# Attention's weights loaded and prepared during the sort, and two banks of counts ahead of the last split

## The chip, the cores and the metric

The kernel runs on one core of a Trainium2 chip. The metric is the device time of one execution in microseconds (us). Three runs of the kernel before gave 3803.45, 3803.49 and 3811.44 us; the median is 3803.49.

The engines are called by their names in the profile: PE (TensorE, the matrix products), DVE (VectorE), ACT (ScalarE), POOL (GpSimd) and SP (SyncE, which here only issues DMA transfers).

## What is computed

The reference has three parts, each added to the running value h, and the kernel computes them as one program:

```python
h = tokenizer(x)                       # 128 samples: 3 x (layer norm, convolution, relu), layer norm, res @ out_w + out_b
h = h + attention(layernorm(h))        # 8 heads: one local, seven linear; then an MLP of 256
h = h + experts(layernorm(h), edges)   # graph attention over 262144 edges + 16384 self loops picks
                                       # 2 of 4 experts for each node; each expert is a 64 -> 128 -> 64 MLP
```

The graph attention needs a softmax over the incoming edges of every node, so the edges are sorted by destination. That sort depends on the edge list alone and runs on VectorE beside the tokenizer.

## The kernel before

The program is a row of four stages (functions): `tokenizer_and_sort`, `attention`, `graph`, `mix_experts`. Each stage is a block in which every engine has its own instruction list, written out by hand; the order within an engine is the order of the code, and semaphores (`wait_ge`, `then_inc`) are the only ties between engines. A stage ends with barriers of all engines and the clearing of its semaphores (`release`, L56 to L60), so the next stage starts on every engine only when the last one has arrived.

**Tokenizer and sort.** 128 samples are worked off in 16 groups of 8. For each group and each of the three convolutions, ACT sums and normalises, POOL works out the statistics and applies gain and shift (`gain` L562, `shift` L568, or L571 for the output), DVE splits the result into an upper part and a rest (`split_layer`, L192 and L194), and PE multiplies both parts (L389). Between these splits DVE runs the bitonic sort of the keys (`stage`, L221 and L226). After every fourth pass of the sort, `between` calls the next split; there are 48 splits. At the end of the sort, when only the last split is still open, the kernel finds for each of 16384 nodes how many blocks of 64 sorted edges lie below it. This is done in eight banks of 16 columns (`rank` on DVE, L325, and on PE, L410): DVE writes four tiles `rows_not_above` (L306), two buffers in turn, PE multiplies them (L420), and DVE compares, sums and adds (L333, L335, L337). `EARLY_BANKS` of the eight stand ahead of the last split on DVE and ahead of the last convolution on PE, the others after them. The result is `block_of` (L345). The last group's output is stored by ACT (L440), and ACT waits for the store before the barrier.

SP issues at the start four pieces of the convolutions' weights, the edges and a few constants (L351 to L358), and later the exchanges of the sort.

**Attention.** At its head SP issues fourteen transfers for the weights (L733 to L740), and only then the first groups of the tokenizer's result (`fetch`, L744). DVE takes node numbers out of the keys (L1155, L1157, L1159), clears a tile of 2048 columns (L1160), waits for all weights (L1161) and prepares them (L1164 to L1180): it scales two weights with the norms' gains, and fills `w_node`. PE then makes ten small products (L794 to L797) for the biases, DVE copies them to SBUF (L1183 to L1185), and `bias_sb` (L1187) lets PE and ACT start with the first group. POOL clears four tiles of `w_2` (L1060), waits for the same weights (L1061), and then issues `look_up(26)` (L1074): one indirect DMA each, which fetches for 128 nodes the block of sorted keys named by `block_of`. 12 more follow in every step, spread between POOL's arithmetic of that step; in step 0 six of them come before its first `pow` (L1123), and `nA` (L1136) comes after that. From here the stage runs over 16 groups in steps, each of which works on three groups at once.

**Graph and mix.** The graph stage reads the edges' source rows with indirect DMAs and products, and scans over the edges of each partition on DVE; five of its tiles (`pre`, `e`, `X`, `RW`, `wv`) have 2560 columns together. The last stage mixes the experts' outputs.

Of the kernel before, what the change touches and what calls it, by code (L numbers as in the profile page):

```python
# [5 lines left out]
F32 = mybir.dt.float32  # L6
# [4 lines left out]
ALU = mybir.AluOpType  # L11
ACT = mybir.ActivationFunctionType
AX = mybir.AxisListType
# [7 lines left out]
LAT = 64  # L21
# [20 lines left out]
EARLY_BANKS = 4  # L42
# [60 lines left out]
def tokenizer_and_sort(nc, d, keys, block_of, blocks_below):  # L103
# [8 lines left out]
    ctx = ExitStack()  # L112
    with ctx:
# [38 lines left out]
        counted = n.sb("samples_counted", [128, BANK])  # L152
        c1 = n.ps("conv1_out", [128, D, GB * J])
# [30 lines left out]
        def _(dve):  # L184
# [15 lines left out]

            def between():
# [67 lines left out]
            cur[0] = 1  # L269
            for level in range(1, LOG_E + 1):  # L270
# [77 lines left out]
        def _(sp):  # L348
# [9 lines left out]
            sp.dma_start(ramp[:, :], d["c_ramp"]).then_inc(S("rank_in"), 16)  # L358

# [19 lines left out]
        def _(pe):  # L379
# [25 lines left out]
            for s in range(0, LOOP0):  # L405
                step(s, s % 2, True, s >= 1, s >= 2)
            with pe.Fori(0, PAIRS) as i:
                for par in range(2):
                    step(2 * i + (LOOP0 + par), par, True, True, True)
# [107 lines left out]
        def _(pool):  # L517
# [12 lines left out]
            pool.wait_ge(S("pool_in"), 96)  # L530

# [72 lines left out]
def attention(nc, d, planes, ordered, srci, ranks):  # L604
# [4 lines left out]
    with ctx:  # L609
# [3 lines left out]
        ident = n.sb("ident", [128, 128])  # L613
        headmask = n.sb("headmask", [128, 128])
        w_out = n.sb("w_out", [128, LAT])
        w_qkv = n.sb("w_qkv", [128, 2, 128])
        w_qkv_g = n.sb("w_qkv_g", [128, 2, 128])
        w_proj = n.sb("w_proj", [128, 128])
        w_1 = n.sb("w_mlp1", [128, 256])
        w_1g = n.sb("w_mlp1_g", [128, 256])  # L620
        w_2 = n.sb("w_mlp2_halves", [128, 2, 2, 128])
        w_gat = n.sb("w_gat", [128, 16])
        w_att = n.sb("w_att", [128, 2, 16])
        w_node = n.sb("w_node", [128, 2, 24])
        att_tmp = n.sb("att_tmp", [128, 2, 16])
        cols = n.sb("norm_cols", [128, 7])
        out_b = n.sb("out_b", [128, LAT])
        proj_b = n.sb("proj_b", [128, LAT])
        mlpT = n.sb("mlp_outT", [128, PC])
        qkv_b = n.sb("qkv_bias", [128, 2, 128])  # L630
        qk_bc = n.sb("qk_bias_cols", [128, 2])
        hid_b = n.sb("hidden_bias", [128, 2])
        shift1 = n.sb("shift1_wide", [128, 128])
# [96 lines left out]
        def _(sp):  # L730
            for t, name in ((ident, "c_ident"), (headmask, "c_headmask"), (w_out, "out_w"), (w_proj, "w_proj"),
                            (w_1, "w_mlp1"), (w_gat, "w_gat"), (cols, "norm_cols")):
                sp.dma_start(t[:, :], d[name]).then_inc(S("w_in"), 16)  # L733
            for i in range(2):
                sp.dma_start(w_2[:, :, i, LAT * i:LAT * (i + 1)], d["w_mlp2"]).then_inc(S("w_in"), 16)
            sp.dma_start(w_qkv[:, :, :], d["w_qkv"]).then_inc(S("w_in"), 16)
            for t, name in ((out_b, "out_b"), (proj_b, "proj_b")):
                sp.dma_start(t[:, :], d[name].partition_broadcast(128)).then_inc(S("w_in"), 16)
            for k in range(2):
                sp.dma_start(w_att[:, k, :], d[f"att{k}"].partition_broadcast(128)).then_inc(S("w_in"), 16)  # L740

# [45 lines left out]
        def _(pe):  # L787
            mm, tr = nc.tensor.matmul, nc.tensor.transpose
            one = dict(start=True, stop=True)
            pe.wait_ge(S("w_in"), 16 * 14)  # L790
            pe.wait_ge(S("w_ready"), 1)

            for k in range(2):
                mm(B7[:, 128 * k:128 * k + 128], shift1[:, :], w_qkv[:, k, :], **one)  # L794
                mm(B7[:, 256 + k:257 + k], w_qkv[:, k, :], cols[:, 1:2], **one)
            for m in range(2):
                last = mm(B6[:, m:m + 1], w_1[0:LAT, 128 * m:128 * (m + 1)], cols[0:LAT, 3:4], **one)  # L797
            last.then_inc(S("bias_ps"), 1)
            pe.wait_ge(S("bias_sb"), 1)

# [175 lines left out]
        def _(act):  # L976
            copy = lambda o, i: act.activation(o, i, ACT.Copy)
            act.wait_ge(S("bias_sb"), 1)
# [75 lines left out]
        def _(pool):  # L1054
# [3 lines left out]
            for i in range(2):  # L1058
                for m in range(2):
                    pool.memset(w_2[:, m, i, LAT * (1 - i):LAT * (2 - i)], 0.0).then_inc(S("pool_ready"), 1)  # L1060
            pool.wait_ge(S("w_in"), 16 * 14)  # L1061
            pool.wait_ge(S("pool_ready"), 6)
# [90 lines left out]
        def _(dve):  # L1153
# [7 lines left out]
            dve.wait_ge(S("w_in"), 16 * 14)  # L1161
            dve.wait_ge(S("pool_ready"), 6)

            v.tensor_scalar(w_qkv_g[:, :, :], w_qkv[:, :, :], cols[:, 0:1], None, ALU.mult).then_inc(S("prep"), 1)  # L1164
            v.tensor_scalar(w_1g[:, :], w_1[:, :], cols[:, 2:3], None, ALU.mult).then_inc(S("prep"), 1)
            v.tensor_copy(shift1[:, :], cols[:, 1:2].broadcast_to([128, 128])).then_inc(S("prep"), 1)
            v.memset(w_node[:, :, :].rearrange("p i c -> p (i c)"), 0.0).then_inc(S("cleared"), 1)
# [191 lines left out]
CW = 64  # L1359
# [887 lines left out]
```

## Time and profile before

| | |
|---|---|
| median of three runs | 3803.49 us |
| profiled execution's own time | 3808.4 us |
| its span | 3806.5 us |
| mean granted clock of PE | 0.892 |
| tokenizer and sort | 0 to 1109 us |
| attention | 1109 to about 1820 us |
| graph and mix | to the end |

```profile
## 1 busy us (share of the span) xinstructions
PE 3064.5 (81%) x13746; PEld 2372.4 (62%) x13746; DVE 2559.7 (67%) x5178; ACT 1925.2 (51%) x5472; POOL 2655.9 (70%) x2356
## 2 busy tenths in 40 slices
PE   5899989898755777886699999999999999998000
PEld 4677767676544545654577777777777777777000
DVE  5798686767743555554456777787777777777367
ACT  3666666566413444544355555555555555554012
POOL 3577777777437765776677777777777777777474
PEclk9999999899856888887899999999999999999555
```

The first part gives each engine's busy time over the whole span. The second cuts the span into 40 slices of 95 us; a digit is the busy share in tenths, and PEclk the granted clock in tenths. The twelfth slice (1047 to 1142 us) holds the end of the tokenizer stage and the start of attention: every engine is less busy there than in the slice ahead of it. Of the page's list of DMA issues one line matters here:

```profile
scratch_res<-normed ACTq DMA_DIRECT2D x16, 512.0 KB, 2.7
```

It is the tokenizer's store: sixteen times, 512 KB each, 2.7 us from issue to landing.

### The profile page before, as it was taken

To read this page: it belongs to the slowest core of one execution; us is meant where nothing else is said; L and a number is where in the kernel's file an instruction comes from. 1 tells how busy PE (TensorE), PEld (TensorE's weight loads), DVE (VectorE), ACT (ScalarE), POOL (GpSimd) and SP (SyncE) were. 2 spreads that over 40 slices of the span, in tenths; PEclk is the share of its full clock that TensorE was granted. 3 is DMA by queue.
4 is the path that set the end of the run, shared out by engine and by line. 5 is a ranking of instruction groups with operands and counts; after the bars stand their busy time and mean duration, and the time that the engine had idled before them with its cause. 6 is when DMAs were issued, how large, how long until landed. Compare 5 with 4: busy or idle time off the path is not lost. (4 is left out here: it accounts for less than half of the span.)

```text
span 3806.5 us, 43902 instructions
## 1 busy us (share of the span) xinstructions
PE 3064.5 (81%) x13746; PEld 2372.4 (62%) x13746; DVE 2559.7 (67%) x5178; ACT 1925.2 (51%) x5472; POOL 2655.9 (70%) x2356
## 2 busy tenths in 40 slices
PE   5899989898755777886699999999999999998000
PEld 4677767676544545654577777777777777777000
DVE  5798686767743555554456777787777777777367
ACT  3666666566413444544355555555555555554012
POOL 3577777777437765776677777777777777777474
PEclk9999999899856888887899999999999999999555
DMA  2000000011121211210222333323333233331633
GB/s 95 9 23 20 22 27 15 21 32 29 39 85 39 40 39 33 34 26 17 76 55 53 83 84 80 84 69 80 76 84 83 66 83 85 84 82 36 147 105 75
DMA packets 176063, 220.37 MB, mean 58 GB/s; under 512 B 112467, under 2 KB 142610, under 8 KB 167922
## 3 DMA queue, kind: packets, MB, share of 16 engines
q10 hardware_dynamic: 23184, 121.65, 9.1%
q1 hardware_dynamic: 99106, 76.64, 7.4%
q0 software_dynamic: 53568, 19.73, 5.5%
q8 instruction: 82, 1.34, 0.1%
q14 instruction: 123, 1.01, 0.1%
HBM read 128.40 MB, written 71.06 MB: 52 GB/s over the span
## 5 line engine op out<-in xcount | busy, mean ns | idle before, releaser
L1526 POOL DMA_INDIRECT gathered<-scratch_node_src,gather_index x1280 | 1253.9, 980 | 404.9 <-issue 389.8
L1588 PE MATMUL rows_ps<-table_plane,window_hot 128*128 128x512 f32 x6144 | 1484.2, 400 | 29.8 <-ACT quarter_rows L1693 22.5
L1588 PEld LDWEIGHTS rows_ps<-table_plane,window_hot 128*128 128x128 f32 x6144 | 1151.1, 189 | 357.8 <-issue 62.8
L389 PE MATMUL conv_out<-conv_in,w_conv 128*128 128x512 f32 x3600 | 900.7, 413 | 152.9 <-DVE conv_in L194 98.7
L389 PEld LDWEIGHTS conv_out<-conv_in,w_conv 128*128 128x128 f32 x3600 | 703.2, 196 | 349.6 <-issue 127.0
L1640 ACT ACTIVATE near_squared<-source_rows,window_rows 128x256 f32<-128x256 f32 x768 | 348.4, 502 | 457.6 <-PE rows_ps L1588 455.7
L1774 DVE TENSOR_SCALAR window_hot<-source_rows,window_rows 128x256 fp32r<-128x256 f32 x768 | 250.8, 368 | 300.8 <-PE rows_ps L1588 298.7
L1789 DVE COPY_PREDICATED rows_ps<-window_bits,rows_ps 128x512 f32<-128x512 int32 (+1 forms) x768 | 427.6, 557 | 17.9 <-PE rows_ps L1588 4.7
L226 DVE TENSOR_TENSOR keys<-keys 128x1024 f32<-128x1024 f32 x232 | 335.5, 1487 | 40.4 <-DMA keys<-keys 37.5
L1643 ACT ACTIVATE window_hot<-near_squared,one_column 128x512 fp32r<-128x512 f32 x384 | 277.8, 723 | 12.5
L480 ACT ACTIVATE relu<-relu,stat 128x128 f32<-128x128 f32 (+1 forms) x384 | 158.5, 503 | 169.2 <-POOL stat L551 169.2
L1693 ACT ACTIVATE quarter_rows<-rows_ps 128x256 f32<-128x256 f32 x384 | 146.7, 382 | 157.2 <-DVE rows_ps L1789 147.1
L221 DVE TENSOR_TENSOR keys<-keys 128x512 f32<-128x512 f32 x220 | 189.5, 922 | 1.4
L562 POOL TENSOR_TENSOR relu<-relu,ln_gain 128x1024 f32<-128x1024 f32 (+1 forms) x48 | 144.9, 3020 | 65.2 <-ACT relu L480 64.6
L471 ACT ACTIVATE act_dump<-relu,stat 128x128 bf16<-128x128 f32 (+1 forms) x384 | 155.4, 408 | 48.2 <-POOL stat L539 48.2
L2153 POOL DMA_INDIRECT segment_rows<-scratch_edge_state,end_index x128 | 140.4, 1097 | 38.7 <-issue 38.2
L1074 POOL DMA_INDIRECT edge_blocks<-scratch_sorted_keys,block_of_node x128 | 130.6, 1021 | 44.1 <-issue 33.6
L549 POOL TENSOR_TENSOR stat<-stat,minus_half 128x8 f32<-128x8 f32 x64 | 136.3, 2130 | 5.0
L1871 DVE TENSOR_TENSOR_SCAN state<-rescale_and_weight,state,weighted 128x64 f32<-128x64 f32 x512 | 139.5, 356 | 0.1
L545 POOL TENSOR_TENSOR stat<-stat,inverse_width 128x8 f32<-128x8 f32 x64 | 37.3, 583 | 146.3 <-ACT act_dump L471 146.0
L1653 ACT ACTIVATE expert_hidden<-expert_hidden_ps,b_expert 128x512 f32<-128x512 f32 x128 | 81.0, 684 | 114.2 <-PE expert_hidden_ps L1567 114.1
L1804 DVE COPY_PREDICATED quarter_rows<-window_bits,quarter_rows 128x768 f32<-128x768 int32 (+2 forms) x192 | 129.1, 672 | 4.8 <-ACT quarter_rows L1693 0.4
(336 smaller groups left out, 4380.9 us busy)
## 6 DMA issues: line engine op xcount, KB each, us to landing
source_rows<-scratch_src_rows ACTq DMA_DIRECT2D x32, 1536.0 KB, 7.6
scratch_edge_state<-state ACTq DMA_DIRECT2D x32, 768.0 KB
gathered<-scratch_node_src,gather_index POOLq DMA_INDIRECT x1280
scratch_expert_out<-expert_out ACTq DMA_DIRECT2D x16, 1024.0 KB, 3.9
ring<-gathered SPq DMA_DIRECT2D x32, 400.0 KB, 2.9
x_raw<-in_x_dram ACTq DMA_DIRECT2D x16, 768.0 KB, 4.2
scratch_res<-normed ACTq DMA_DIRECT2D x16, 512.0 KB, 2.7
res_group<-scratch_res SPq DMA_DIRECT2D x16, 512.0 KB
```

The costliest lines, as they stand in the source:

```text
L221: did(nc.vector.tensor_tensor(b[:, up, h], a[:, up, 0], a[:, up, 1], ALU.min if up == h else ALU.max))
L226: did(nc.vector.tensor_tensor(b[:, h], a[:, 0], a[:, 1], ALU.max if h else ALU.min))
L389: m = nc.tensor.matmul(out[:, bank, :].rearrange("p (b j) -> p b j", j=J), wt(a), src[par][:, b, :, dd, kh:kh + J], start=(i == 0 and q == ...
L471: o = act.activation(dump[k][:, b, :], src[:, b, :], ACT.Square, bias=stat[k][:, 1, b:b + 1], accum_out=stat[k][:, 2, b:b + 1])
L480: o = act.activation(src[:, b, :], src[:, b, :], ACT.Identity, scale=stat[k][:, 4, b:b + 1], bias=stat[k][:, 5, b:b + 1])
L1526: pool.indirect_dma_start(stage[par][:, f, :], None, d["node_src"], off(ap=idx[par][:, f:f + 1], axis=0))\
L1588: m = mm(gps[b % 2][:, t, :], pick_hot[b % 2][:, k, 128 * t:128 * t + 128], planes[plane][:, k, :, :].rearrange("p h c -> p (h c)"), start ...
L1640: m = act.activation(near[b % 2][:, k, :], src_row[c % 2][:, 128 * BT * b:128 * BT * (b + 1)], ACT.Square, bias=lo_of[:, 1, 2 + k:3 + k])
L1643: act.activation(pick_hot[b % 2][:, 2:4, :], near[b % 2][:, :, :], ACT.Relu, scale=-1.0, bias=one_col[:, :]).then_inc(S("hot_near"), 1)
L1693: act.activation(quarter[:, BT * b:BT * (b + 1), :], gps[b % 2][:, :, 0:128], ACT.Copy).then_inc(S("quarter"), 1)
L1774: m = v.tensor_scalar(pick_hot[b % 2][:, k, :], row_of, lo_of[:, 0, k:k + 1], None, ALU.is_equal)
L1789: v.copy_predicated(rows[:, :, 0:w], mask, rows[:, :, w:2 * w]).then_inc(S("halved"), 1)
```

## The change

Nothing is computed differently. Three things are moved:

- The weights' tiles, twenty of them, become slices of one buffer of 2635 columns, `weights_then_scans`, which is allocated ahead of the tokenizer stage. The fourteen transfers that fill them are issued by SP in the tokenizer stage, behind the constants. DVE's preparation (`weights_ready`) stands behind the preparation of the keys and ahead of the first pass of the sort; PE's ten products stand behind its step 3 and ahead of its loop; DVE takes over their sums (`weight_sums`) behind split 18, which is group 7 of the first convolution. POOL's four clears stand ahead of its first sum. The attention stage has none of this, and neither PE nor ACT waits for `bias_sb`.
- The graph stage's five tiles `pre`, `e`, `X`, `RW` and `wv` become slices of the same buffer.
- `EARLY_BANKS` is 2 and not 4.

```diff
-EARLY_BANKS = 4
+EARLY_BANKS = 2
+def views(shared, shapes):
+    at, found = 0, []
+    for shape in shapes:
+        wide = math.prod(shape)
+        flat = shared[:, at:at + wide]
+        found.append(flat if len(shape) == 1 else flat.rearrange("p (a b) -> p a b", b=shape[1]) if len(shape) == 2
+                     else flat.rearrange("p (a b c) -> p a b c", b=shape[1], c=shape[2]))
+        at += wide
+    return found
+WEIGHT_SHAPES = ((128,), (128,), (LAT,), (2, 128), (2, 128), (128,), (256,), (256,), (2, 2, 128), (16,), (2, 16), (2, 24), (2, 16), (7,), (LAT,), (LAT,), (2, 128), (2,), (2,), (128,))
...
+            def weights_ready():
+                v = nc.vector
+                dve.wait_ge(S("w_in"), 16 * 14)
+                v.tensor_scalar(w_qkv_g[:, :, :], w_qkv[:, :, :], cols[:, 0:1], None, ALU.mult).then_inc(S("prep"), 1)
...
+            def weight_sums():
+                v = nc.vector
+                dve.wait_ge(S("bias_ps"), 1)
+                v.tensor_copy(qkv_b[:, :, :].rearrange("p k c -> p (k c)"), prep_ps[:, 0:256]).then_inc(S("prep"), 1)
+                v.tensor_copy(qk_bc[:, :], prep_ps[:, 256:258]).then_inc(S("prep"), 1)
+                v.tensor_tensor(hid_b[:, :], prep_ps[:, 258:260], hid_b[:, :], ALU.add).then_inc(S("prep"), 1)
             def between():
...
                     split_layer(*splits[at])
+                    if at == 18:
+                        weight_sums()
...
             cur[0] = 1
+            weights_ready()
             for level in range(1, LOG_E + 1):
...
             sp.dma_start(ramp[:, :], d["c_ramp"]).then_inc(S("rank_in"), 16)
+            for t, name in ((ident, "c_ident"), (headmask, "c_headmask"), (w_out, "out_w"), (w_proj, "w_proj"),
+                            (w_1, "w_mlp1"), (w_gat, "w_gat"), (cols, "norm_cols")):
+                sp.dma_start(t[:, :], d[name]).then_inc(S("w_in"), 16)
...
             for s in range(0, LOOP0):
                 step(s, s % 2, True, s >= 1, s >= 2)
+            mm, one = nc.tensor.matmul, dict(start=True, stop=True)
+            pe.wait_ge(S("w_ready"), 1)
+            for k in range(2):
+                mm(prep_ps[:, 128 * k:128 * k + 128], shift1[:, :], w_qkv[:, k, :], **one)
...
+            for i in range(2):
+                for m in range(2):
+                    pool.memset(w_2[:, m, i, LAT * (1 - i):LAT * (2 - i)], 0.0).then_inc(S("w_halves"), 1)
...
-            pool.wait_ge(S("w_in"), 16 * 14)
-            pool.wait_ge(S("pool_ready"), 6)
+            pool.wait_ge(S("pool_ready"), 2)
...
-        pre = n.sb("score_sum", [128, HEADS, CW])
-        e = n.sb("score", [128, HEADS, CW])
-        X = n.sb("exponents", [128, 2 * HEADS, CW])
-        RW = n.sb("rescale_and_weight", [128, 2 * HEADS, CW])
-        wv = n.sb("weighted", [128, 16, CW])
+        pre, e, X, RW, wv = views(shared, ((HEADS, CW), (HEADS, CW), (2 * HEADS, CW), (2 * HEADS, CW), (16, CW)))
```

## Rows read from the trace of the kernel before

**Rows 1.** Busy times by stretch: stretch, length, then busy us (instructions) per engine.

```profile
1109.00:1127.00 18.00, 2.78 (x12) 2.71 (x12) 8.80 (x20) 0.00 (x0) 6.63 (x11) 0.50 0.57 200
```

**Rows 2.** Timeline of VectorE: start, duration, line, operation, count, idle time before.

```profile
1053.68 0.17 DVE L337 TENSOR_TENSOR blocks_below<-samples_counted,conv_out 128x16 f32<-128x16 f32 x1
1053.77 6.43 DVE L306 TENSOR_SCALAR rows_not_above<-ramp,last_destination 128x512 fp32r<-128x512 f32 x4
...
1085.71 0.93 DVE L306 TENSOR_SCALAR rows_not_above<-ramp,last_destination 128x512 fp32r<-128x512 f32 x2 [17.79 <-PE conv_out L420]
...
1089.20 0.17 DVE L337 TENSOR_TENSOR blocks_below<-samples_counted,conv_out 128x16 f32<-128x16 f32 x1
...
1093.56 0.17 DVE L337 TENSOR_TENSOR blocks_below<-samples_counted,conv_out 128x16 f32<-128x16 f32 x1
...
1102.09 0.29 DVE L345 CAST block_of_node<-blocks_below 128x128 uint32<-128x128 f32 x1
```

**Rows 3.** Timeline of GpSimd at the end of the tokenizer stage.

```profile
1052.16 2.40 POOL L568 TENSOR_TENSOR relu<-relu,ln_shift 128x1024 f32<-128x1024 f32 x1
...
1099.95 2.34 POOL L562 TENSOR_TENSOR relu<-relu,ln_gain 128x1024 f32<-128x1024 f32 x1 [3.30 <-ACT relu L480]
1102.37 2.34 POOL L571 TENSOR_TENSOR normed<-relu,ln_shift 128x1024 f32<-128x1024 f32 x1
```

**Rows 4.** Timeline of all engines where the attention stage starts.

```profile
1104.74 0.34 ACTq L440 DMA_DIRECT2D scratch_res<-normed  x1
1109.16 0.35 SPq L733 DMA_DIRECT2D ident<-in_c_ident_dram  x1
...
1109.21 0.52 POOL L1057 MEMSET qsoft<- 128x512 f32 x1
1109.21 1.60 DVE L1155 TENSOR_SCALAR keys<-keys 128x2048 int32<-128x2048 int32 x1 [6.83 <-PEq L60]
...
1113.84 1.76 DVE L1160 MEMSET zero_rows<- 128x2048 f32 x1 [0.37 <-issue]
...
1116.52 0.91 SPq L744 DMA_DIRECT2D res_group<-scratch_res  x2
...
1120.86 0.35 DVE L1164 TENSOR_SCALAR w_qkv_g<-w_qkv,norm_cols 128x256 f32<-128x256 f32 x1 [5.25 <-DMA w_att<-in_att_dram]
1121.11 1.10 POOL L1074 DMA_INDIRECT edge_blocks<-scratch_sorted_keys,block_of_node  x1 [9.99 <-DMA w_att<-in_att_dram]
...
1123.28 0.19 DVE L1180 COPY hidden_bias<-norm_cols 128x2 f32<-128x2 f32 x1
```

**Rows 5.** Waits of PE in the attention stage: total, times, longest.

```profile
PE bank L944 <- POOL nA L1136: 33.6, 1, 33.6
```

**Rows 6.** Timeline of VectorE and GpSimd, at two places where they meet.

```profile
390.06 2.87 DVE L192 CAST conv_in<-relu 128x1024 fp32r<-128x1024 f32 x1 [5.79 <-POOL relu L568]
392.96 3.31 DVE L194 TENSOR_TENSOR conv_in<-relu,conv_in 128x1024 fp32r<-128x1024 f32 x1
...
1286.42 1.74 POOL L1074 DMA_INDIRECT edge_blocks<-scratch_sorted_keys,block_of_node  x1 [0.16 <-issue]
...
1286.82 1.22 DVE L1318 CAST edge_blocks<-destinations 128x2048 f32<-128x2048 int32 x1
```

**Rows 7.** Timelines of SP, VectorE and PE in the sort.

```profile
24.69 0.47 SPq L358 DMA_DIRECT2D ramp<-in_c_ramp_dram  x1
...
61.79 0.96 DVE L192 CAST conv_in<-x_raw 128x1536 fp32r<-128x1536 f32 x1 [6.93 <-POOL x_raw L568]
...
241.37 55.56 PE L389 MATMUL conv_out<-conv_in,w_conv 128*128 128x512 f32 x225 [5.28 <-DVE conv_in L194]
...
451.94 2.86 DVE L192 CAST conv_in<-relu 128x1024 fp32r<-128x1024 f32 x1 [4.77 <-POOL relu L568]
```

**Rows 8.** Timeline of PE: the last convolution.

```profile
1068.02 17.30 PE L389 MATMUL conv_out<-conv_in,w_conv 128*128 128x512 f32 x60 [3.99 <-issue]
```

**Rows 9.** GpSimd's add of proj_b: count, duration min/median/max ns, first and last start.

```profile
L1146 POOL TENSOR_TENSOR u_plus_bias<-u_plus_bias,proj_b x16: 1263/1268/1273, 1171.5 to 1740.0; 128x512 f32<-128x512 f32 x16
```

More of the change, by code:

```diff
@@ L1 @@
+import math
 import numpy as np
@@ L152, in tokenizer_and_sort @@
         counted = n.sb("samples_counted", [128, BANK])
+        ident, headmask, w_out, w_qkv, w_qkv_g, w_proj, w_1, w_1g, w_2, w_gat, w_att, w_node, att_tmp, cols, out_b, proj_b, qkv_b, qk_bc, hid_b, shift1 = weights
+        prep_ps = n.ps("weight_sums", [128, 512])
         c1 = n.ps("conv1_out", [128, D, GB * J])
@@ L358, in _ @@
             sp.dma_start(ramp[:, :], d["c_ramp"]).then_inc(S("rank_in"), 16)
+            for t, name in ((ident, "c_ident"), (headmask, "c_headmask"), (w_out, "out_w"), (w_proj, "w_proj"),
+                            (w_1, "w_mlp1"), (w_gat, "w_gat"), (cols, "norm_cols")):
+                sp.dma_start(t[:, :], d[name]).then_inc(S("w_in"), 16)
+            for i in range(2):
+                sp.dma_start(w_2[:, :, i, LAT * i:LAT * (i + 1)], d["w_mlp2"]).then_inc(S("w_in"), 16)
+            sp.dma_start(w_qkv[:, :, :], d["w_qkv"]).then_inc(S("w_in"), 16)
+            for t, name in ((out_b, "out_b"), (proj_b, "proj_b")):
+                sp.dma_start(t[:, :], d[name].partition_broadcast(128)).then_inc(S("w_in"), 16)
+            for k in range(2):
+                sp.dma_start(w_att[:, k, :], d[f"att{k}"].partition_broadcast(128)).then_inc(S("w_in"), 16)
             for done, src, bits in exchanges:
@@ L406, in _ @@
                 step(s, s % 2, True, s >= 1, s >= 2)
+            mm, one = nc.tensor.matmul, dict(start=True, stop=True)
+            pe.wait_ge(S("w_ready"), 1)
+            for k in range(2):
+                mm(prep_ps[:, 128 * k:128 * k + 128], shift1[:, :], w_qkv[:, k, :], **one)
+                mm(prep_ps[:, 256 + k:257 + k], w_qkv[:, k, :], cols[:, 1:2], **one)
+            for m in range(2):
+                last = mm(prep_ps[:, 258 + m:259 + m], w_1[0:LAT, 128 * m:128 * (m + 1)], cols[0:LAT, 3:4], **one)
+            last.then_inc(S("bias_ps"), 1)
             with pe.Fori(0, PAIRS) as i:
@@ L530, in _ @@
             pool.wait_ge(S("pool_in"), 96)
+            for i in range(2):
+                for m in range(2):
+                    pool.memset(w_2[:, m, i, LAT * (1 - i):LAT * (2 - i)], 0.0).then_inc(S("w_halves"), 1)
             def mean(k, g, par):
@@ L601, in gathers_until, with attention @@
     return 0 if step < 0 else min(B, GATHERS[0] + GATHERS[1] * (step + 1))
-def attention(nc, d, planes, ordered, srci, ranks):
+def attention(nc, d, planes, ordered, srci, ranks, weights):
     ctx = ExitStack()
@@ L612, in attention @@
         P2, PC = GB // 2, GB // 2 * 128
[L613 to L628, printed above, removed]
+        ident, headmask, w_out, w_qkv, w_qkv_g, w_proj, w_1, w_1g, w_2, w_gat, w_att, w_node, att_tmp, cols, out_b, proj_b, qkv_b, qk_bc, hid_b, shift1 = weights
         mlpT = n.sb("mlp_outT", [128, PC])
[L630 to L633, printed above, removed]
         con = n.sb("minus_one_half", [128, 1, GB])
@@ L730, in _ @@
         def _(sp):
[L731 to L740, printed above, removed]
             def fetch(g, par):
@@ L2177, in program @@
             blocks_below = ctx.enter_context(nc.sbuf_tensor("blocks_below", [128, B], F32))
-            cur = tokenizer_and_sort(nc, d, keys, block_of, blocks_below)
+            shared = ctx.enter_context(nc.sbuf_tensor("weights_then_scans", [128, sum(math.prod(w) for w in WEIGHT_SHAPES)], F32))
+            weights = views(shared, WEIGHT_SHAPES)
+            cur = tokenizer_and_sort(nc, d, keys, block_of, blocks_below, weights)
             planes = [ctx.enter_context(nc.sbuf_tensor(f"table_plane{i}", [128, KS, HS, 16], F32R)) for i in range(2)]
```

62 lines of the change are left out of this document (19 added, 43 removed).

## The prediction, made before the result was known

> **What bounds the kernel now.** I read the stages first, in the busy times by stretch: from 1109 to 1127 us PE works for 2.78 of 18 us and ACT not at all [rows 1]; it is the seam at which the attention stage starts. Second, the timeline of every engine round that seam, since each stage ends in a barrier of all engines and whatever arrives last sets the next stage's start. VectorE's block_of ends at 1102.38 [rows 2], GpSimd's last add at 1104.71 [rows 3], and ACT issues the last store at 1104.74 [rows 4]. The attention stage's first instruction stands at 1109.16, 4.42 after that; the page's list of DMA issues has 2.7 from issue to landing for this store, so the barrier itself takes about 1.7. Third, who is late once the stage runs. VectorE waits until 1120.86 for w_att, the last of the weights, GpSimd starts its look-ups at 1121.11, and the prepared weights are there at 1123.47 [rows 4]. But then PE waits 33.6 us, in one piece, for GpSimd's nA [rows 5]: GpSimd has 26 look-ups ahead of its first arithmetic and six more before its first pow, one every 1.25 or so. So the attention stage starts at the pace of GpSimd's look-ups, not of PE. All later work waits in a chain behind that stage and through further barriers; a shift of its start is a shift of the end.
>
> **The weights' loading.** Fourteen transfers and the preparation leave the head of the attention stage. What counts is GpSimd: it waited for those transfers with everything behind it. Of its clears the two that stay end at 1109.73 [rows 4], the four of w_2 go. The first look-up then stands some 0.7 after the stage's start, instead of 1121.11 - 1109.16 = 11.95: 11.25 earlier. VectorE's and PE's chains gain more (the res groups were issued at 1116.52, behind the weights, and are now first in SP's queue), but both wait for GpSimd anyway, 33.6 before and a few us longer after.
>
> Against it: the look-ups are now issued while VectorE runs its four operations over 2048 columns, from 1109.21 to 1115.60 [rows 4], which were over before. One look-up of before shows what that does: issued at 1286.42, it took 1.74, and ended at 1288.16, 0.12 behind the 2048-column cast beside it (1286.82 + 1.22 = 1288.04) [rows 6]; look-ups by themselves come every 1.25. Laid out on that model, the look-ups start 0.7, 2.1, 3.45 and 4.7 after the stage's start, beside operations that end at 1.65, 3.05, 4.3 and 6.44. The first three are hardly later than without them, the fourth ends at 6.55 instead of 5.65; with small change from the others I take 1.0. Bounds: 0, and 5.7, if GpSimd got nothing done until 1115.60 (6.44 - 0.7). The gain is 11.25 - 1.0 = **10.2**, between 5.5 and 11.25.
>
> The look-up that ended 0.12 behind the cast is what the Trainium skill describes (SBUF — State Buffer, Who interferes with whom): VectorE and GpSimd share a port pair under an exclusive lock, and the second to ask waits until the first is through. Another section of that page (A bandwidth-pool intuition that's wrong) has a GpSimd-issued DMA of 620 ns take 3100 beside a copy; at 2.5 us more on each of four look-ups the gain would be an estimated 1 us instead of 10, so this is a rule that speaks against the change, and the trace shows only 0.8 for it.
>
> **What is added to the sort stage.** SP issues the fourteen transfers behind ramp, from 25.2 [rows 7]; they took 7.4 to issue before (1109.16 to 1116.52) and were there 4.4 after the last [rows 4], so I expect them landed by 37. The exchange transfers queued behind them on SP come hundreds of us later. VectorE comes to the wait only after its key preparation, about 42.9, and spends 2.61 there (1120.86 to 1123.47 [rows 4]). Behind it stand four passes and then the second split, which waited 6.93 for GpSimd until 61.79 [rows 7]: hidden, 4.3 of the wait are left. The three sums behind split 18 (about 421) are at most 1.0 together, by 0.35 for a multiply of 256 columns [rows 4]; the split at 451.94 behind them waited 4.77 [rows 7]: hidden. They don't wait for PE, which is past that point by then. PE's small products took 2.78 at the lower clock [rows 1]; they fall in the 5.28 for which PE waits ahead of the step at 241.37 [rows 7]: hidden. GpSimd's four clears stand ahead of its first sum, for which it waits on ACT anyway. If the covers failed, VectorE's part would cost 3.6. I take 0, bounds 0 and 3.6; no gain, since no work leaves this stage.
>
> **Two banks instead of four ahead of the last split.** Before, VectorE had bank 1 done at 1053.85 [rows 2], banks 2 and 3 came next, then the split, and PE's last convolution ran from 1068.02 for 17.30 to 1085.32 [rows 8]. Now the split follows bank 1. It waits for GpSimd's shift, which ends at 1054.56 [rows 3], 0.7 later, and at once GpSimd goes on with gain and shift of the other group, a pair as wide as that at 1099.95, which took 4.8 [rows 3]. A split that starts right behind such a shift took 2.87 + 3.31 at 390.06, one of seven like it [rows 6]. So the split ends near 1060.75, the convolution starts at 1060.85, 7.2 earlier, and ends at 1078.15.
>
> The store's side of the barrier moves by these 7.2 and would let the attention stage start at 1102.0. VectorE's side does not. It waited 17.79 during the convolution [rows 2] and waits again, because bank 2's products now stand behind it on PE. Then it has six banks to do instead of four. The first ended 4.05 behind the convolution (1089.37), the next 4.36 later (1093.56 against 1089.20), and block_of ended 17.06 behind it [rows 2]. With two more banks: 17.06 + 8.72 = 25.8. Besides, GpSimd's pair at 14.6 to 19.4 behind the convolution [rows 3], which before met only the end of VectorE's work there, now meets rows_not_above operations. Four of these took 6.43 beside such a pair [rows 2], more than a whole bank with nothing beside it; following the order through, with each blocked until the pair's operation ends, I get 2.4, between 0 and 4.8 (the pair's length). VectorE ends at 1078.15 + 25.8 + 2.4 = 1106.35, and the barrier's 1.7 put the attention stage at 1108.05: **1.1** earlier. VectorE takes the store's place as the last to arrive, and most of the 7.2 is lost. Bounds: the pair costs 4.8, and the stage starts 1.3 later than before; or the split is done at full speed, in 2.0, with the convolution from 1056.6, which gives 5.4, and 7.8 if the pair costs nothing.
>
> **The sum.** 10.2 + 1.1 + 0 = 11.3 us. The profiled execution took 3808.4 (span 3806.5) and would take 3797.1; the median of the runs, 3803.49, is 4.9 below the profiled one, and I carry that over: **3792.2 us**. The outer bounds are gains of 11.25 + 7.8 = 19 and 5.5 - 1.3 - 3.6 = 0.6.
>
> **Rivals.** *A, the seam takes most of it back.* VectorE's wide operations starve the look-ups (5.5 instead of 10.2), and the six banks end no earlier than the store did (0): 3798.0. For it: a look-up of 1.74, and 6.43 for four small operations. Against: that look-up was held for one operation, not for several in a row. *B, the split is not disturbed:* 10.2 + 5.4 = 15.6, 3787.9. Against: the seven splits; for it: this one waits only 0.7, so little has to shift. *C, slower.* The weights' tiles become slices of one buffer, and those behind the 7-column norm_cols begin at an odd multiple of four bytes, proj_b among them. GpSimd reads proj_b in 16 adds of 1.27 in the attention stage [rows 9], where others wait for it. At half speed these cost 16 x 1.27 = 20.3, and the time is 3812.5; it decides from 0.7 per add, where the gain of 11.3 is gone. No row has such an operand on GpSimd, for or against. *D, nothing changes,* because something other than weights bounds the attention stage's start: 3803.5. PE's 33.6 for GpSimd, which itself waited for the weights, speaks against it.
>
> **How the numbers follow.** The forecast (gain 8 to 14) has 0.62, A 0.16, B 0.10, C 0.07, D 0.05. 0.2% is 7.6 us, about what can be told from no change. Faster by more are the forecast and B: 0.72. Within it A and D: 0.21. Slower C: 0.07. The range takes in A and B and leaves out C and D: 3785.5 to 3800.5.
>
> **What would show it.** Right: the first look-up less than 1 us after the stage's start and the fourth near 1.8; PE's wait for nA above 33.6; VectorE's block_of behind the last store; the last convolution from about 1061; the second split still at 61.8. Wrong: a convolution from about 1057 (B); look-ups with gaps until 6 us after the start (A); adds of proj_b above 1.27 (C); a sort that ends later, with the last split's bank 1 behind 1054 (the covers failed).

## The result, and the profile after

The changed kernel took 3795.02 us (median of 22 runs) beside 3804.52 for the kernel before (22 runs on the same chip): 9.5 us less, ratio 0.9978 with a 95% interval from 0.9969 to 0.9988. That is a gain of 4.6 to 11.8 us, against a forecast gain of 11.3. The profiled execution took 3798.5 with a span of 3796.7 (before: 3808.4 and 3806.5), at a mean granted clock of 0.893 (0.892). Of all runs told of below one was slow, a run of weights_only that took 4201.74 us at a granted clock of 0.71, and its ratio leaves that run out.

First the end of the tokenizer stage in the trace of after: timelines of VectorE, GpSimd, PE and ACT (start, duration, engine and line, operation, idle time before it and what ended that). Lines from L210 to L645 are those that stood between L192 and L571 before.

```profile
1038.88 0.19 DVE L346 TENSOR_SCALAR sample_keys<-keys 128x32 int32<-128x32 int32 x1
...
1054.26 2.34 POOL L642 TENSOR_TENSOR relu<-relu,ln_shift 128x1024 f32<-128x1024 f32 x1
1056.63 2.81 DVE L210 CAST conv_in<-relu 128x1024 fp32r<-128x1024 f32 x1 [3.44 <-POOL relu L642]
...
1059.47 3.24 DVE L212 TENSOR_TENSOR conv_in<-relu,conv_in 128x1024 fp32r<-128x1024 f32 x1
...
1062.82 16.60 PE L451 MATMUL conv_out<-conv_in,w_conv 128*128 128x512 f32 x60 [11.65 <-issue]
...
1091.65 0.17 DVE L389 TENSOR_TENSOR blocks_below<-samples_counted,conv_out 128x16 f32<-128x16 f32 x1
...
1096.37 2.40 POOL L645 TENSOR_TENSOR normed<-relu,ln_shift 128x1024 f32<-128x1024 f32 x1
...
1097.89 0.17 DVE L389 TENSOR_TENSOR blocks_below<-samples_counted,conv_out 128x16 f32<-128x16 f32 x1
...
1107.01 0.23 DVE L397 CAST block_of_node<-blocks_below 128x128 uint32<-128x128 f32 x1
```

The split is slow (2.81 + 3.24), as it was at 390.06 [rows 6]; the last convolution starts at 1062.82 instead of 1068.02 and takes 16.60 instead of 17.30 [rows 8]. GpSimd's last add ends at 1098.77 instead of at 1104.71 [rows 3], and the store behind it is issued at 1098.80 instead of 1104.74 [rows 4]. VectorE has six banks behind the convolution; two of them, from 1091.65 to 1097.89 and from there to 1102.84 (its last operation, the same L389), meet GpSimd's pair and take 6.24 and 4.95 where one by itself takes 4.36 [rows 2]. Its block_of ends at 1107.24 and is now what the barrier waits for.

Then the seam (the end of one stage and the start of the next), the first look-ups and GpSimd's first pow in the same trace:

```profile
1108.90 1.60 DVE L1183 TENSOR_SCALAR keys<-keys 128x2048 int32<-128x2048 int32 x1 [1.66 <-PEq L61]
1109.71 2.18 POOL L1102 DMA_INDIRECT edge_blocks<-scratch_sorted_keys,block_of_node  x1 [0.29 <-POOL qsoft L1089]
...
1110.53 1.23 DVE L1185 TENSOR_SCALAR destinations<-keys 128x2048 int32<-128x2048 int32 x1
...
1111.79 1.23 DVE L1187 CAST edge_blocks<-destinations 128x2048 f32<-128x2048 int32 x1
...
1112.19 1.66 POOL L1102 DMA_INDIRECT edge_blocks<-scratch_sorted_keys,block_of_node  x1 [0.30 <-issue]
...
1113.39 1.76 DVE L1188 MEMSET zero_rows<- 128x2048 f32 x1 [0.38 <-issue]
1114.16 0.94 POOL L1102 DMA_INDIRECT edge_blocks<-scratch_sorted_keys,block_of_node  x1 [0.30 <-issue]
1115.40 0.94 POOL L1102 DMA_INDIRECT edge_blocks<-scratch_sorted_keys,block_of_node  x1 [0.30 <-issue]
...
1151.62 1.67 POOL L1151 TENSOR_TENSOR statA<-statA,minus_one_half 128x8 f32<-128x8 f32 x1
```

The fourth look-up and GpSimd's first pow, the operation on statA, stood as follows before; they are compared further down:

```profile
1125.03 0.94 POOL L1074 DMA_INDIRECT edge_blocks<-scratch_sorted_keys,block_of_node  x1 [0.30 <-issue]
...
1162.00 1.68 POOL L1123 TENSOR_TENSOR statA<-statA,minus_one_half 128x8 f32<-128x8 f32 x1
```

VectorE stood idle for 1.66 ahead of the new stage, where it was idle for 6.83 before [rows 4]: it arrives last. The first look-up is issued 0.81 behind VectorE's first operation of the stage; before it was issued 11.90 behind it (1121.11 and 1109.21) [rows 4]. In the 18 us from 1108, PE is busy for 5.64 (in rows 1, a stretch one us later of before, 2.78) and GpSimd for 13.51 (6.63), which this row of the busy times by stretch shows (stretch, length, PE, PE's weight loads, VectorE, ACT, GpSimd, clock, DMA share, GB/s):

```profile
1108.00:1126.00 18.00, 5.64 (x24) 5.06 (x24) 9.01 (x11) 1.65 (x2) 13.51 (x14) 0.50 0.80 292
```

The waits of PE (total, times, longest) and GpSimd's add of proj_b (count, shortest, median and longest ns) answer [rows 5] and [rows 9]:

```profile
PE bank L977 <- POOL nA L1164: 37.8, 1, 37.8
```

```profile
L1174 POOL TENSOR_TENSOR u_plus_bias<-u_plus_bias,weights_then_scans x16: 1271/1274/1282, 1161.1 to 1729.5; 128x512 f32<-128x512 f32 x16
```

PE is ready earlier and waits longer for GpSimd's nA, 37.8 against 33.6 (38.2 in the second execution, told of in the next section). The adds take 1.274 us against 1.268.

Last, what was added to the sort, on VectorE:

```profile
42.91 0.35 DVE L224 TENSOR_SCALAR weights_then_scans<-weights_then_scans 128x256 f32<-128x256 f32 x1
...
45.30 18.55 DVE L272 TENSOR_TENSOR keys<-keys 128x512 f32<-128x512 f32 x16
63.77 0.95 DVE L210 CAST conv_in<-x_raw 128x1536 fp32r<-128x1536 f32 x1
```

The preparation runs without a wait for a transfer (the next operation, at 45.30, is the sort's), from 42.91 to 45.39, 2.48 us in all. PE's products stand at 236.02 in the same trace, and PE still waits 4.44 for VectorE behind them, until 241.94.

### The profile page after: what moved, and what is told of

It reads as the page before. It is cut to its first block and busy times, and to the rows that moved or that the text cites. A ratio compares the mean times of both kernels' runs of the same rounds, so it can differ in the third digit from the quotient of the medians.

```text
span 3796.7 us, 43896 instructions
## 1 busy us (share of the span) xinstructions
PE 3064.6 (81%) x13746; PEld 2372.5 (62%) x13746; DVE 2560.1 (67%) x5177; ACT 1925.0 (51%) x5472; POOL 2657.8 (70%) x2356
## 5 line engine op out<-in xcount | busy, mean ns | idle before, releaser
L277 DVE TENSOR_TENSOR keys<-keys 128x1024 f32<-128x1024 f32 x232 | 331.5, 1469 | 40.7 <-DMA keys<-keys 37.8
L1869 DVE TENSOR_TENSOR_SCAN state<-weights_then_scans,state 128x64 f32<-128x64 f32 x640 | 170.5, 354 | 0.1
L2151 POOL DMA_INDIRECT segment_rows<-scratch_edge_state,end_index x128 | 140.6, 1098 | 38.7 <-issue 38.2
L1102 POOL DMA_INDIRECT edge_blocks<-scratch_sorted_keys,block_of_node x128 | 131.6, 1028 | 34.4 <-issue 33.9
```

The costliest lines, as they stand in the source:

```text
L277: did(nc.vector.tensor_tensor(b[:, h], a[:, 0], a[:, 1], ALU.max if h else ALU.min))
L1869: m = v.tensor_tensor_scan(st[par][:, :, k], RW[:, h, :], src, st[1 - par][:, CW - 1, k:k + 1], ALU.mult, ALU.add)
L2151: pool.indirect_dma_start(seg[:, b, :], None, d["edge_state"], bass.IndirectOffsetOnAxis(ap=end_i[:, b:b + 1], axis=0))\
```

## Reading two traces of one program first

The two traces' seams lie 0.31 us apart (1109.21 and 1108.90), while the forecast for the banks was 1.1. To know what such a difference is worth, the changed kernel was run once more, unchanged.

> The kernel after, unchanged, beside the others of this call. It shows what two executions of one program differ by. Theory: the seam between tokenizer and attention comes out as before (last convolution 22 to 25 us behind the end of the sort, fourth look-up 6.5 behind the stage's start), the end of the sort moves by 1 or 2 us either way, and attention's steps differ from those of the first trace by 1 to 3 us in several places, so that the graph stage starts up to 15 us away from its time in the first trace. Rival (the drift of +1.3 us in the sort is the price of the preparation of the weights there): the sort ends at 1038.9 again, 1.3 later than before. Ratio to the kernel before 0.9978, as it was.

Measured: 3793.96 us median (12 runs), ratio 0.9976 [0.9964, 0.9988]. Three numbers were read from every trace of this study: the end of the sort (first operation on sample_keys), the stage's start (first 2048-column operation of VectorE, for wide_later GpSimd's clear of qsoft), and the start of the first pow of attention, on statA, which has the look-ups before it.

| kernel | early banks | sort ends | stage start behind it | first pow behind stage start | attention's last table_group behind the first |
|---|---|---|---|---|---|
| before | 4 | 1037.61 | 71.60 | 52.79 | 566.4 |
| weights_only | 4 | 1037.59 | 71.76 | 43.71 | 576.7 |
| banks_only | 2 | 1038.02 | 69.93 | 52.69 | 573.5 |
| after | 2 | 1038.88 | 70.02 | 42.72 | 566.4 |
| after_again | 2 | 1038.16 | 70.04 | 43.23 | 559.9 |
| wide_later | 2 | 1037.65 | 69.77 | 42.72 | 573.4 |
| numbers_early | 2 | 1037.43 | 69.46 | 42.17 | 573.2 |
| more_wide | 2 | 1037.23 | 69.48 | 45.48 | 566.5 |
| three_banks | 3 | 1036.70 | 67.65 | 43.14 | 556.3 |
| three_numbers | 3 | 1038.31 | 67.62 | 42.54 | 562.9 |

The sort's end moves by 0.7 between two executions of the same program, and without any order: the two kernels without the preparation end it at 1037.61 and 1038.02, the eight with it between 1036.70 and 1038.88, at 1037.74 in the mean. So the rival that names a price of 1.3 in the sort falls, and no cost of the preparation can be told from that scatter. The last column is the same work in all ten kernels (the first step's copy to the sixteenth's) and lies between 556 and 577 us; after and after_again, one program, differ by 6.5 there. A single trace's span thus says little about a gain of 10 us; the two middle columns, which are differences within one trace over a short stretch, repeat to some 0.5 us. All that follows is read from them.

## The two parts, each alone

```diff
 # banks_only: the kernel before, with
-EARLY_BANKS = 4
+EARLY_BANKS = 2
```

> The kernel before with EARLY_BANKS 2 and nothing else. Theory (whatever arrives last at the barrier decides): the sort ends at 1037.6 as before, the last convolution starts near 1060.9 instead of 1068.0, block_of is made at about 1106 behind the last store, and the attention stage starts at 1107.5 to 1108, 1.2 to 1.7 us earlier; the time falls by as much, too little to be told from none. Rival (the convolution's start decides): the stage starts 7 earlier, and the time falls by 7.

Measured: 3804.34 us (12 runs), ratio 0.9985 [0.9973, 0.9998]; the kernel before, run beside it, 3806.45.

```diff
 # weights_only: the kernel after, with
-EARLY_BANKS = 2
+EARLY_BANKS = 4
```

> The changed kernel with EARLY_BANKS 4. Theory: all but about 1.5 us of the gain is the weights'. The sort ends 1.3 us later than in the kernel before, the attention stage starts at about 1110.3, its first look-up 0.85 after that, its fourth 6.5 after (15.9 in the kernel before); the span is 8 us shorter than before. Rival (the gain needs the banks too, since the stage's start binds): less than 4 us shorter.

Measured: 3798.33 us (11 runs), ratio 0.9972 [0.9959, 0.9984]. Two expected numbers missed: the sort ended at 1037.59 and not 1.3 later, and the profiled span, 3806.2, was 0.3 below that of before and not 8; in this one execution the last column of the table, 576.7, is 10.3 above that of before, which hides the gain. The seam in the trace of weights_only, ACT and VectorE:

```profile
1104.87 0.34 ACTq L511 DMA_DIRECT2D scratch_res<-normed  x1
1109.35 1.60 DVE L1183 TENSOR_SCALAR keys<-keys 128x2048 int32<-128x2048 int32 x1 [6.84 <-PEq L61]
```

and of banks_only:

```profile
1097.88 0.34 ACTq L440 DMA_DIRECT2D scratch_res<-normed  x1
1107.95 1.60 DVE L1155 TENSOR_SCALAR keys<-keys 128x2048 int32<-128x2048 int32 x1 [1.63 <-PEq L60]
```

Near the start of the sort, banks_only, which has no preparation there, reads as follows (its second split comes without a wait):

```profile
43.17 18.58 DVE L221 TENSOR_TENSOR keys<-keys 128x512 f32<-128x512 f32 x16
61.67 0.95 DVE L192 CAST conv_in<-x_raw 128x1536 fp32r<-128x1536 f32 x1
```

With four early banks the store is last at the barrier (VectorE idle for 6.84), with two VectorE is (1.63). To within 1 us the parts don't disturb each other. The weights shorten "first pow behind stage start" from 52.79 to 43.71, by 9.1, and from 52.69 in banks_only to 42.72 and 43.23 in after, by 10.0 and 9.5. The banks shorten the column before it from 71.60 and 71.76 to between 69.46 and 70.04, mean 69.8: 1.9. From the end of the sort to the first pow, before needs 124.39, after 112.74 and after_again 113.27: 11.65 and 11.12 less. The intervals of the timed ratios of the two parts overlap, so the timing by itself would not have told their shares; the traces do.

## What holds the first look-ups

The first two look-ups took 2.18 and 1.66 where the prediction had 1.1 and 1.05 for them (its layout starts the second 1.4 behind the first). Either VectorE's operations over 2048 columns hold them, or they are slow because they are the first. wide_later keeps VectorE from these operations until the look-ups of block_in0 have landed.

```diff
 # wide_later: the kernel after, ahead of VectorE's first 2048-column operation
+            dve.wait_ge(S("block_in0"), 16 * BATCH)
```

> The changed kernel, but VectorE waits for the first eight look-ups ahead of its four operations over 2048 columns. Theory (a look-up is held by the operations beside it): the first two look-ups take 1.1 and 0.94 instead of 2.18 and 1.66, the fourth starts 4.7 after the stage's start instead of 6.55, and one or two look-ups behind the eighth take about 1 us more each; the total differs by under 1 us from the changed kernel. Rival (a stage's first look-ups are slow by themselves, or because of the res transfers): the first two still take about 2.2 and 1.7.

Measured: 3795.6 us (11 runs), ratio 0.9968 [0.9957, 0.9979]. Its trace, GpSimd and VectorE:

```profile
1108.23 1.10 POOL L1102 DMA_INDIRECT edge_blocks<-scratch_sorted_keys,block_of_node  x1 [0.29 <-POOL qsoft L1089]
...
1119.63 1.26 DVE L1184 TENSOR_SCALAR keys<-keys 128x2048 int32<-128x2048 int32 x1 [13.88 <-DMA edge_blocks<-scratch_sorted_keys,block_of_node]
1119.64 1.38 POOL L1102 DMA_INDIRECT edge_blocks<-scratch_sorted_keys,block_of_node  x1 [0.30 <-issue]
...
1121.32 2.22 POOL L1102 DMA_INDIRECT edge_blocks<-scratch_sorted_keys,block_of_node  x1 [0.30 <-issue]
```

The first look-up now takes 1.10 and the second, at 1109.63, 0.96, and the slow ones (1.38, 2.22) stand eleven us later, beside the moved operations. The hold belongs to those operations. The slow look-ups end at 1121.02 and 1123.54, 0.13 behind the end of the first operation and 0.12 behind that of the third, which ran from 1122.19 for 1.23 (the second ran from 1120.93 for 1.23): the first of them, begun within 0.01 of an operation's start, was held over that operation alone, the second over two. The first pow doesn't come earlier for it (42.72 behind the stage's start, as in after), because the look-ups behind are held instead.

How long one is held was asked with more of the same operations, more_wide:

```diff
 # more_wide: the kernel after, ahead of VectorE's first 2048-column operation
+            v.tensor_scalar(srci, ordered, NODES - 1, None, ALU.bitwise_and).then_inc(S("again"), 1)
+            dve.wait_ge(S("again"), 1)
+            (three more, each waiting for the one before it)
```

> Four more copies of the first 2048-column operation stand ahead of it at the start of the attention stage, each behind the one before it. Their results are the same. VectorE then has seven such operations in a row (after: three) ahead of the clear, some 1.25 to 1.6 us each, 9 to 10.5 us in all. Look-ups of after began 0.86 behind the stage's first VectorE operation and took 2.18, 1.66, 0.94, 0.94. Theory (a look-up gives way to the wide operations as long as they follow one another, and gets in between two of them only at every second one): the look-ups of this stretch take 2.2 to 2.8 each, three or four of them fall beside the seven operations, the fourth starts 9 to 10 us behind the stage's start (after: 6.5), and each ends about 0.1 behind the end of an operation. Rival 1 (a look-up is held for one operation only): 1.2 to 1.6 each, the fourth starts near 6 as in after. Rival 2 (held until the row of operations is over): the first look-up alone takes 9 us or more. Rival 3 (the first two look-ups are slow for a reason of their own, a cold queue): 2.2, 1.7, 0.9, 0.9 as in after. One profiled execution; its total time isn't compared.

Measured (one execution, 3795.03 us). GpSimd and VectorE in its trace:

```profile
1107.52 2.18 POOL L1102 DMA_INDIRECT edge_blocks<-scratch_sorted_keys,block_of_node  x1 [0.29 <-POOL qsoft L1089]
1110.01 2.21 POOL L1102 DMA_INDIRECT edge_blocks<-scratch_sorted_keys,block_of_node  x1 [0.30 <-issue]
1112.52 2.22 POOL L1102 DMA_INDIRECT edge_blocks<-scratch_sorted_keys,block_of_node  x1 [0.30 <-issue]
1115.04 1.66 POOL L1102 DMA_INDIRECT edge_blocks<-scratch_sorted_keys,block_of_node  x1 [0.30 <-issue]
...
1108.35 1.23 DVE L1185 TENSOR_SCALAR keys<-keys 128x2048 int32<-128x2048 int32 x1
...
1110.87 1.23 DVE L1189 TENSOR_SCALAR keys<-keys 128x2048 int32<-128x2048 int32 x1
...
1113.39 1.23 DVE L1193 TENSOR_SCALAR destinations<-keys 128x2048 int32<-128x2048 int32 x1
1114.65 1.23 DVE L1195 CAST edge_blocks<-destinations 128x2048 f32<-128x2048 int32 x1
1116.26 1.76 DVE L1196 MEMSET zero_rows<- 128x2048 f32 x1 [0.38 <-issue]
```

The second, fourth and sixth operation end at 1109.58, 1112.10 and 1114.62, and the first three look-ups at 1109.70, 1112.22 and 1114.74: each is held over two operations and ends 0.12 behind the second. Rivals 1 (one operation each), 2 (to the end of the row) and 3 (slow by itself) fall for this place. The fourth began in the seventh operation, the last one, and took 1.66; the clear of as many columns at 1116.26 held nobody. The expectation's start of the fourth was too late (9 to 10; it is 8.3 behind the stage's start of 1106.71), since three look-ups of 2.2 and their gaps are 7.5 and not 9. The four added operations cost the first pow 2.3 to 2.8 (45.48 against 43.23 and 42.72).

What the runs show is the length, not the inside: one reading is that a look-up asks twice, and that each request waits for the operation that is running then. It would fit the 1.66 too (the first request held until the seventh operation's end, the second free), and the two look-ups that were held over one operation only: that at 1286.42 [rows 6], begun 0.40 ahead of it, and that of 1.38 in wide_later, begun with it. It was not tested by itself, so the cause of the second operation's hold stays open.

numbers_early takes one of the three operations away from that place and puts it where VectorE waits for the last convolution:

```diff
 # numbers_early: behind the last split
+            v.tensor_scalar(keys[1 - cur[0]][:, :].bitcast(I32), ordered, NODES - 1, None, ALU.bitwise_and).then_inc(S("numbers"), 1)
 # and at attention's head
-            v.tensor_scalar(srci, ordered, NODES - 1, None, ALU.bitwise_and).then_inc(S("srci"), 1)
 ...
```

> The kernel after, with the first of attention's 2048-column operations (the source numbers) moved into VectorE's wait for the last convolution, right behind the last split. Two such operations and the clear are left at the stage's start. Theory: the operation fits into the idle 17 us there, so the stage starts at the same time; the first look-up still meets two operations, but the second meets none: the fourth look-up starts 5.4 behind the stage's start instead of 6.5, and the time is about 1 us below after (0.1 to 1.6; less than the timing alone can tell, so it is read in the trace). Rival (the first look-ups are slow by themselves): the fourth starts at 6.5 again. If the moved operation holds up GpSimd's pair of gain and shift instead, the last output comes up to 1.6 later and the stage starts no earlier.

Measured: 3793.93 us (12 runs), ratio 0.9968 [0.9955, 0.9981]. Look-ups of 2.18, 0.96, 0.94 and 0.94; the fourth 5.81 behind the stage's start, against 6.50 in after and 6.51 in after_again: 0.7 earlier, where 1.1 was expected. The moved operation ran at 1060.93 in 1.22, in time that VectorE waited anyway. The first pow is 42.17 behind the stage's start, 0.55 and 1.06 earlier than in the two traces of after. The total can't tell this from after.

## A third bank ahead of the split

The two kernels stand on two sides of an optimum: with four early banks the store is last at the barrier; with two VectorE is last, by 1107.24 - 1098.80 - 2.6 (the store's time to landing) = 5.8 us, more than one bank.

```diff
 # three_banks: the kernel after, with
-EARLY_BANKS = 2
+EARLY_BANKS = 3
```

> The changed kernel with EARLY_BANKS 3. Theory: bank 2 runs in the time in which the last split is held up by GpSimd's pair anyway; the split then takes 2.0 instead of 6.1 and the convolution starts at 1063.5, 0.7 later than with two banks, but VectorE has one bank (4.36) less behind it: block_of at about 1103, the attention stage from about 1104.7, 4 us earlier than with two banks. Rival (two is best, because a later split delays everything): the stage starts no earlier than 1108.9.

Measured: 3792.97 us (12 runs), ratio 0.9967 [0.9956, 0.9978]. VectorE at the bank and the split, and ACT and VectorE at the end of the stage:

```profile
1050.98 8.53 DVE L358 TENSOR_SCALAR rows_not_above<-ramp,last_destination 128x512 fp32r<-128x512 f32 x4
...
1060.92 0.69 DVE L210 CAST conv_in<-relu 128x1024 fp32r<-128x1024 f32 x1
1061.64 1.23 DVE L212 TENSOR_TENSOR conv_in<-relu,conv_in 128x1024 fp32r<-128x1024 f32 x1
...
1099.46 0.34 ACTq L511 DMA_DIRECT2D scratch_res<-normed  x1
1102.46 0.23 DVE L397 CAST block_of_node<-blocks_below 128x128 uint32<-128x128 f32 x1
```

With the third bank ahead of it, the split comes behind GpSimd's pair and takes 0.69 + 1.23 = 1.92 instead of 6.05, while the bank's own operations meet the pair: its four rows_not_above take 8.53 from 1050.98. The last convolution starts 26.27 behind the sort's end (1062.97 - 1036.70) instead of 23.94: 2.3 later, for a bank of 4.36 that VectorE no longer has behind it. VectorE is still last (1102.69 against 1099.46 + 2.6 = 1102.1), but hardly. The stage starts 67.65 behind the sort's end, 4.0 less than with four banks and 2.1 less than the mean with two. I had expected the convolution 0.7 later and the stage 4 earlier than with two; the later convolution took back the rest.

three_numbers has both edits.

> The kernel after with three banks ahead of the last split and the source numbers' operation right behind that split. Expected from three banks alone: the last split takes 0.7 + 1.2 instead of 2.8 + 3.2, the last convolution starts where it starts in after or 0.2 later, and VectorE has five banks behind it instead of six, so the attention stage starts 4.4 us earlier than after (2.3 to 5, with the end of the sort as it falls in that execution). With the moved operation the fourth look-up starts 1.1 earlier in the stage. Together 5.5 us below after, at a ratio to the kernel before near 0.9965. Rival (VectorE is not what the stage start waits for in after): no earlier than after, and only the look-ups gain 1.1. Rival (the three-bank kernel's time came from a lucky attention stage alone): ratio as after's, 0.998.

Measured: 3790.72 us (11 runs), ratio 0.9969 [0.9956, 0.9981], the lowest median of the study, though the ratios of wide_later, numbers_early and three_banks (0.9967 and 0.9968) can't be told from it. The stage starts 67.62 behind the sort's end and the fourth look-up 5.81 behind that. My expectation for it missed: I had expected the stage 4.4 us earlier than in after; measured from the sort's end it is 2.4 (67.62 against 70.02 and 70.04), at the low end of what I had left room for. I had taken the 4.4 from the absolute starts of two traces (1108.90 and 1104.35) whose sorts ended 2.2 apart. From the sort's end to the first pow it needs 110.16, which is 14.2 less than before and 2.6 to 3.1 less than after; the timing (3790.72 beside 3793.96 for after_again, run beside it) doesn't contradict that but can't prove it, as both intervals overlap.

## Why the prediction was right, and where it was off

The mechanism was right; two terms of the sum were mis-sized in opposite directions, and the hold of the look-ups was laid to the wrong operation.

- **What bounds the start: right.** GpSimd's look-ups set the pace: as they came 9.3 earlier, the first pow came 9 to 10 earlier, and PE's wait for nA grew from 33.6 to 37.8. That a shift of the stage's start is a shift of the end also shows in the two profiled executions, whose last column is the same 566.4: graph's first gather of source rows came 10.4 earlier (1812.78 against 1823.21), and the span is 9.8 shorter.
- **Weights' loading, forecast 10.2.** The fourth look-up stands 15.82 behind VectorE's first operation before (1125.03), 6.50 after: 9.3. The first was 0.81 behind it (forecast 0.7), so the gap is the hold: I took 1.0, it is 1.8. The step that was off is the layout, and twice. It let a look-up through at the end of one operation; the only row I had, the look-up of 1.74 at 1286.42 [rows 6], had met one operation, and I carried it to a place where three follow at 0.03 us, where the first look-up came through after two. And nearly all of the 1.0 was the fourth look-up, held by the clear (6.55 instead of 5.65); the clear held none. That the 1.0 came within 0.8 of the hold is thus partly luck: the 1.8 came from the first two look-ups, where the layout had some 0.25 (4.7 for the fourth's start against 0.7 + 3 x 1.25 = 4.45).
- **The Trainium skill's lock rule (SBUF — State Buffer, Who interferes with whom).** It says the one who asks second waits until the first is through. The look-ups of 2.18 to 2.22 ended 0.12 to 0.13 behind the end of an operation of VectorE, which agrees, but they had waited for two of them; those of 1.66 ended 0.8 behind one. The look-up at 1286.42 had even begun 0.40 ahead of the operation that held it, so the start of an instruction in the trace is not enough to tell who asked first. The 2.5 us extra on each look-up, for which the prediction named that page's section on the bandwidth pool as speaking against the change, never came; the most was 2.22 - 0.94 = 1.28.
- **The sort, forecast 0.** Right within the scatter of 1 us. The exact sign that I named, the second split still at 61.79, was wrong: it came at 63.77, without idle time, so the cover of 6.93 was gone in this trace. It was not the preparation that took it: the sixteen operations ahead of that split took 18.55 in after, 11.87 and 11.92 in after_again and weights_only, same sort, where the split stands at 65.66 and 64.99 and waits 8.33 and 8.34; and banks_only, which has no preparation, has 18.58 too, and no wait (its trace stands with the two parts above). The kernel before took 11.97 for them, so these passes run in two forms, with and without the preparation; what chooses between them was not tried. By the split at 118.72 of before all are level again (118.83, 118.57, 118.06). The wait ahead of that split (18.51 before, 18.11 in after) is far longer than the preparation, and is the cover.
- **Two banks, forecast 1.1; 1.9 from six traces against two, and 1.6 in the profiled one.** In the trace of after GpSimd's shift ended at 1056.60. From there: 6.22 to the convolution (forecast 6.29), 16.60 for it (17.30, the duration of before, as I kept it), 27.82 to block_of's end (25.8 + 2.4 = 28.2), 1.61 to the stage's start (1.7). Each term is right to 0.7. The shift itself came 17.7 behind the sort's end instead of 16.95, which takes 0.8 back. The contention with the pair, 6.24 + 4.95 - 2 x 4.36 = 2.5, was forecast at 2.4. VectorE took the store's place, as forecast: with two banks it is idle for 1.66, with four for 6.84.
- **The difference of 0.31 between the two profiled seams** is this 1.58 less the 1.27 by which the sort happened to end later.
- **Rivals.** A (look-ups starved, 5.5; banks 0): the hold was 1.8 of a possible 5.7, and the banks gained. B (the split not disturbed): it took 2.81 + 3.24; it is undisturbed with three banks (0.69 + 1.23), and was so with the four of before. C (proj_b slow at its odd place): 1.274 against 1.268 us. D: the weights did bound the start.
- **The sum.** 9.3 + 1.9 = 11.2 at the seam against a forecast 11.3, as the errors of the two terms cancelled, by luck: one 0.9 too high, the other 0.8 too low. The total, 9.5, holds this within its interval. The forecast median, 3792.2, is 2.8 below the measured one.

## What to carry to other kernels

Loads and preparation at the head of a stage cost what the slowest chain waits for them, here GpSimd's and not PE's. Moved into the stage before, where the engines have waits, they cost nothing that the traces can tell; of the 11.1 us by which the first look-up came earlier, 9.3 were left at the fourth, as the look-ups now met VectorE's operations. Of work that can stand on either side of a wait, the best amount is where the two arrivals at the next barrier meet: look at who is idle ahead of it, and by how much, and count what the neighbours' operations do to the one you move (the split behind GpSimd's pair 6.05, beyond it 1.92). When traces of single executions are compared, measure each step from an anchor inside its own trace, and run one kernel twice before a difference of one us is explained.

## What the runs showed that I had not expected

- A look-up beside VectorE's operations over 2048 columns that follow at 0.03 us can be held over two of them: 2.18, 2.21, 2.22 against 0.94 alone (1.10 for the attention stage's first, when nothing holds it). A clear of the same size, 1.76 long, held none (look-ups of 0.94 at 1114.16 in after).
- VectorE's first wide operation after the barrier takes 1.60 in nine of the ten traces, whichever of them stands first (L1183 in after, the next one in numbers_early); in wide_later, where it comes eleven us later, the same operation took 1.26. In the nine it begins within 0.01 of GpSimd's clear of qsoft (128x512, 0.52); whether that is the cause was not tried.
- Attention's steps differ between executions. From one table_group copy to the next, three_banks has 34.3, 32.0, 36.1 and 34.4 for the tenth to thirteenth step where banks_only has 37.6, 37.6, 37.6 and 37.5. In the stretches 1530 to 1615 and 1615 to 1700 the granted clock was 0.86 and 0.89 in three_banks, 0.78 and 0.80 in banks_only, so the long steps go with a lower clock; which of the two brings the other, no run here settles. Over the stage it makes up to 20 us (556.3 to 576.7), twice the change under study.
